# Second sweep of a two-layer kernel in three roles: attention, feed-forward net and mixture each of another batch

### What is the reference?

```python
h = _layernorm(x) * (1 + ca) + sa
x = x + ga * _L1_attn_ref(h, ...)
h = _layernorm(x) * (1 + cb) + sb
x = x + gb * _L1_ffn_ref(h, ...)

# _L1_attn_ref: 16 heads of 64, linear attention over 64 random features
attn_out = einsum('bnhd,hdo->bno', num / den[..., None], Wo)
out1 = _layernorm(x + attn_out, ln1_g, ln1_b)
ffn = jax.nn.elu(out1 @ W1 + b1) @ W2 + b2          # 128 -> 512 -> 128
return _layernorm(out1 + ffn, ln2_g, ln2_b)

# _L1_ffn_ref: a shared gated net and a mixture of 16 experts of 64, the best two of a token
shared = einsum('bls,ds->bld', silu(x @ sfc1.T) * (x @ sfc2.T), sfc3)
top_w, top_idx = top_k(einsum('bld,ed->ble', x, gate_w), 2)
dispatch = zeros((T, 16)).at[rows, top_idx].add(softmax(top_w))
moe = einsum('teh,te,edh->td', silu(einsum('td,ehd->teh', x, w1)), dispatch, w2)
return moe + shared
```

### What was edited?

A turn s serves three batches: attention of s, feed-forward net of s - 1, mixture of s - 2. The mixture's ten chunks stand one to a slot in slots 1 to 10, its gates in slot 0, its dispatch in slots 1 to 3. The feed-forward net's four chunks stand one to a slot in slots 1 to 4 (second product in 2 to 5), its norms in slots 6 to 10. The key values of batch s + 1 are made in slots 9 and 10. There is one more turn at the end, in which only the mixture of the last batch runs. For elu, ScalarE computes max(-x, 0) out of PSUM and then exp of its negative; VectorE's minimum is gone. The residual is kept in a second buffer for the mixture's turn, by one GpSimd copy a batch; the two gate rows have buffers of their own. The code that waits for a bank looks for the bank's last user over turns.

```diff
+        ATT, FEED, MOE, KEYS = 0, -1, -2, 1
+        XQ = {q + 1: q for q in range(NX)}
+        DOWN = {7: (0, 1), 8: (2, 3), 9: (4, 5), 10: (6, 7), 11: (8, 9)}
+        WF = {f + 1: f for f in range(FC)}
+        WD = {f + 2: f for f in range(FC)}
+        HALVES, NORM7 = 9, 10
-        XQ = {7: (0, 1), 8: (2, 3), 9: (4, 5), 10: (6, 7), 11: (8, 9)}
-        DOWN = {8: (0, 1), 9: (2, 3), 10: (4, 5), 11: (6, 7)}
-        NORM7, GATES, DISPATCH, HALVES = 6, 7, 8, 9
-        WF = {1: (0, 1), 2: (2, 3)}
-        WD = {2: (0, 1), 3: (2, 3)}
...
+            for s in range(-1, 3):
+                step(s)
+            with nc.Fori(3, NB - 1, engines=[eng.engine], hint_back_edge=True) as i:
+                step(i)
+            for s in range(NB - 1, NB + 2):
+                step(s)
...
 elu on ScalarE
-                    act.activation(vb[:, f % 2, :], bankD(f"w{f}")[:, :], ACT.Identity,
-                                   bias=b1c[:, f:f + 1]).then_inc(vb_ok.sem, 1)
-                    act.wait_ge(*em_ok(d, f + 1))
-                    act.activation(ee[:, f % 2, :], ee[:, f % 2, :], ACT.Exp).then_inc(ee_ok.sem, 1)
+                    act.activation(vb[:, f % 2, :], bankD(f"w{f}")[:, :], ACT.Identity, bias=b1c[:, f:f + 1])
+                    act.activation(ee[:, f % 2, :], bankD(f"w{f}")[:, :], ACT.Relu, scale=-1.0,
+                                   bias=nb1[:, f:f + 1]).then_inc(vb_ok.sem, 1)
+                    act.wait_ge(*vb_ok(d, f + 1))
+                    act.activation(ee[:, f % 2, :], ee[:, f % 2, :], ACT.Exp, scale=-1.0).then_inc(ee_ok.sem, 1)
...
 elu on VectorE
-                    dve.tensor_scalar(ee[:, f % 2, :], vb[:, f % 2, :], 0.0, None, ALU.min).then_inc(em_ok.sem, 1)
...
 a turn on TensorE, after
+                def step(s):
+                    c, d, e, n = roles(s)
+                    for slot in range(SLOTS):
                         if c is not None and slot < M:
+                            query(slot, c, "q", s)
+                        if slot == 0:
+                            if d is not None:
+                                freeD(pe, "turn5", s)
+                                norm_pe(pe, L5, bankD("turn5"), ident, d)
+                            if e is not None:
+                                logits(e, s)
+                        if c is not None and at_slot(slot, 4) is not None:
                             output(at_slot(slot, 4), c)
                         if c is not None and slot < M:
+                            query(slot, c, "d", s)
                         if c is not None and slot == 3:
                             residual(c)
+                        if d is not None and slot == NORM7:
+                            freeD(pe, "turn7", s)
+                            norm_pe(pe, L7, bankD("turn7"), ident, d)
+                        if e is not None and slot in XQ:
+                            hidden(XQ[slot], e, s)
                         if c is not None and at_slot(slot, 1) is not None:
+                            turn_features(at_slot(slot, 1), c, s)
+                        if e is not None and slot in XQ:
+                            factor(XQ[slot], e, s)
                         if c is not None and at_slot(slot, 2) is not None:
                             numerators(at_slot(slot, 2), c)
+                        if c is not None and at_slot(slot, 3) is not None:
+                            turn_quotient(at_slot(slot, 3), c, s)
                         if d is not None:
+                            if slot in WF:
+                                feed_first(WF[slot], d, s)
+                            if slot in WD:
+                                feed_second(WD[slot], d, e)
+                        if e is not None:
+                            if slot == 1:
+                                turn_dispatch(e, s)
+                            for q in DOWN.get(slot, ()):
+                                down(q, e, d)
+                        if n is not None:
+                            if slot == HALVES:
+                                value_sums(n, s)
+                            if slot == HALVES + 1:
+                                key_values(n, s)
...
 the end of a turn on VectorE, after the slots
+                    if c is not None:
+                        dve.wait_ge(*wo_ok(c, M))
+                        dve.wait_ge(*L5.turned(c, 0))
+                        norm_stats(dve, L5, attn, c, passed)
                     if n is not None:
                         keys(n)
+                    if c is not None:
+                        norm_apply(dve, L5, attn, c)
+                    if e is not None:
+                        dve.wait_ge(*mo(e, 1))
+                        dve.wait_ge(*ob_ok(e, 0))
+                        dve.wait_ge(*gab2_in(e, 16))
+                        dve.tensor_tensor(fo[:, :, :], ffn, mid(gab2[:, :], J), ALU.mult).then_inc(fin.sem, 1)
```

More of the change, by code:

```diff
@@ L1345, in sweep_two @@
         x2 = sb("x2s", [P, J, D])
-        gab = sb("gab", [P, 2, D])
+        gab = sb("gab", [P, D])
+        gab2 = sb("gab2", [P, D])
+        nb1 = sb("nb1", [P, FC])
         gg = sb("gg", [P, D])
@@ L1378, in sweep_two @@
             sem(n) for n in ("w2_in", "init2", "nmx_ok", "passed2", "w_high", "w_low"))
-        h3_in, kv_in, x2_in, gab_in, res_out = (sig(n, 16) for n in ("h3_in", "kv_in", "x2_in", "gab_in", "res_out"))
-        gab_in.per = 32
+        h3_in, kv_in, x2_in, gab_in, gab2_in, res_out = (
+            sig(n, 16) for n in ("h3_in", "kv_in", "x2_in", "gab_in", "gab2_in", "res_out"))
         L5, L6, L7 = (Norm(sb, sig, n, e) for n, e in (("n5", EPS_ENC), ("n6", EPS_ENC), ("n7", EPS_MOD)))
@@ L1408, in sweep_two @@
[L1408 to L1416, removed]
+        SLOTS = M + 4
+        ATT, FEED, MOE, KEYS = 0, -1, -2, 1
+        XQ = {q + 1: q for q in range(NX)}
@@ new lines, in sweep_two, with at_slot @@
+        DOWN = {7: (0, 1), 8: (2, 3), 9: (4, 5), 10: (6, 7), 11: (8, 9)}
+        WF = {f + 1: f for f in range(FC)}
+        WD = {f + 2: f for f in range(FC)}
+        HALVES, NORM7 = 9, 10
+        def at_slot(slot, lag):
+            return slot - lag if 0 <= slot - lag < M else None
+        orderC, orderD = [], [("turn5", FEED, L5.out, 1), ("lg", MOE, gidx, 1)]
+        for slot in range(SLOTS):
+            if slot < M:
+                orderC += [(f"q{slot}", ATT, qsq, slot + 1), (f"d{slot}", ATT, qu, slot + 1)]
+            if at_slot(slot, 1) is not None:
+                orderC += [(f"t{slot - 1}", ATT, qT_ok, slot)]
+            if at_slot(slot, 3) is not None:
+                orderC += [(f"a{slot - 3}", ATT, aT_ok, slot - 2)]
+            if slot == HALVES:
+                orderC += [("vs0", KEYS, evs_ok, 1), ("vs1", KEYS, evs_ok, 2)]
+            if slot == HALVES + 1:
+                orderC += [("kv0", KEYS, kvb_ok, 1), ("kv1", KEYS, kvb_ok, 1)]
+            if slot == NORM7:
+                orderD += [("turn7", FEED, L7.out, 1)]
+            if slot in XQ:
+                q = XQ[slot]
+                orderD += [(f"x{q}", MOE, sl_ok, q + 1), (f"y{q}", MOE, hm_ok, q + 1)]
+            if slot in WF:
+                orderD += [(f"w{WF[slot]}", FEED, vb_ok, WF[slot] + 1)]
+            if slot == 1:
+                orderD += [("dT", MOE, d_rem, 1)]
@@ L1418, in bank, with batch_at, make_ring @@
+        def batch_at(s, off):
+            if not isinstance(s, int):
+                return s + off if off >= 0 else s - (-off)
+            return s + off if 0 <= s + off < NB else None
+        def make_ring(order, first, size):
+            place = {name: n for n, (name, _, _, _) in enumerate(order)}
             def bank(name):
                 return banks[first + place[name] % size]
[L1421 to L1430, removed]
@@ L1454, in sweep, with free @@
-        def sweep(eng, step):
[L1457 to L1463, removed]
+            def free(pe, name, s):
+                at = place[name]
+                same = [u for n, u in enumerate(order) if n % size == at % size]
+                mine = [u for n, u in enumerate(order) if n % size == at % size and n < at]
+                for back, uses in ((0, mine), (1, same), (2, same)):
+                    for _, off, done, count in reversed(uses):
+                        batch = batch_at(s, off - back)
+                        if batch is not None:
+                            pe.wait_ge(*done(batch, count))
+                            return
@@ new lines, in make_ring, with roles @@
+            return bank, free
+        bankC, freeC = make_ring(orderC, 0, 2)
+        bankD, freeD = make_ring(orderD, 5, 2)
+        def roles(s):
+            return tuple(batch_at(s, off) for off in (ATT, FEED, MOE, KEYS))
+        def sweep(eng, step):
+            for s in range(-1, 3):
[4 more added lines that the diff above has]
+                step(s)
@@ L1478, in load_feed, with load_gate @@
                 def load_feed(d):
-                    sp.wait_ge(*x3_ok(d, 0))
```

(207 more changed lines are left out.)

104 lines of the change are left out of this document (49 added, 55 removed).

### Where does the old version spend its time?

How to read it: one execution, slowest core, us unless ns; L and a number is a source line. 1 busy time by engine, 2 the same in 40 slices (tenths; PEclk the granted TensorE clock), 3 DMA queues, 4 the chain that set the end, 5 groups by cost and what they waited for, 6 DMA issues and landing times. The chain is left out here.

```text
span 3627.6 us, 53483 instructions
## 1 busy us (share of the span) xinstructions
PE 2920.3 (81%) x15912; PEld 2143.3 (59%) x15912; DVE 2813.8 (78%) x4814; ACT 1952.1 (54%) x4744; POOL 888.7 (24%) x590
## 2 busy tenths in 40 slices
PE   2387889888988888888889867888888888888876
PEld 1164566556655665566556546666666666667665
DVE  3999999999999999999997246666666666666664
ACT  3466768676867686767675423333333333333332
POOL 0443333333333333333332000011111111111111
PEclk6588999999999999999999989999999999999998
DMA  2000000000000000000000020000000000000000
GB/s 103 8 4 14 17 19 3 19 16 19 3 19 19 16 3 19 19 16 3 16 17 17 12 74 10 17 16 16 16 16 16 16 16 16 16 16 16 16 8 11
DMA packets 49771, 64.31 MB, mean 18 GB/s; under 512 B 3584, under 2 KB 36416, under 8 KB 49184
## 3 DMA queue, kind: packets, MB, share of 16 engines
q1 hardware_dynamic: 47392, 54.93, 4.7%
q10 hardware_dynamic: 2304, 8.46, 0.6%
HBM read 41.78 MB, written 21.60 MB: 17 GB/s over the span
## 5 line engine op out<-in xcount | busy, mean ns | idle before, releaser
L789 POOL TENSOR_TENSOR acc<-acc,zz 128x1024 f32<-128x1024 f32 x256 | 608.4, 2376 | 1006.1 <-DVE h L1104 958.7
L1104 DVE TENSOR_TENSOR_SCAN h<-dec,u 128x1024 f32<-128x1024 f32 x256 | 585.4, 2287 | 13.2 <-issue 4.9
L918 PEld LDWEIGHTS bank<-one_sb,hid 128*128 128x128 f32 x4096 | 481.4, 193 | 30.9 <-issue 17.3
L918 PE MATMUL bank<-one_sb,hid 128*128 128x128 f32 x4096 | 483.3, 276 | 14.6 <-ACT hid L654 14.6
L866 PE MATMUL bank<-S,pick_sb 96*128 96x512 bf16 x512 | 209.4, 414 | 254.0 <-DVE zz L1116 141.0
L158 POOL TENSOR_SCALAR n_ve<-n_mv 128x4 f32<-128x4 f32 x96 | 54.4, 567 | 1360.2 <-DVE n_mv L141 1360.2
L622 ACT ACTIVATE dec<-dt,aneg 128x512 f32<-128x512 f32 (+1 forms) x512 | 341.4, 723 | 63.7 <-DVE h L1104 48.0
L1116 DVE TENSOR_TENSOR zz<-h,bank 128x1024 f32<-128x1024 f32 x256 | 312.5, 1221 | 10.5 <-PE bank L866 0.3
L866 PEld LDWEIGHTS bank<-S,pick_sb 96*128 96x128 bf16 x512 | 50.0, 98 | 447.5 <-DVE zz L1116 204.8
L1097 DVE TENSOR_TENSOR u<-dtx,bank 128x1024 f32<-128x1024 f32 x256 | 309.9, 1211 | 0.4 <-PE bank L866 0.3
L654 ACT ACTIVATE hid<-banks,one_sb 128x512 f32<-128x512 f32 x304 | 208.4, 691 | 106.5 <-PE bank L918 64.5
(11 more groups left out here) (265 smaller groups left out, 6975.8 us busy)
## 6 DMA issues: line engine op xcount, KB each, us to landing
kv_dram<-Gs ACTq DMA_DIRECT2D x16, 516.5 KB, 3.1
kvl<-kv_dram SPq DMA_DIRECT2D x16, 516.5 KB, 3.6
xs<-in_x SPq DMA_DIRECT2D x16, 256.0 KB, 2.8
x<-in_x SPq DMA_DIRECT2D x16, 256.0 KB, 2.9
x_dram<-x SPq DMA_DIRECT2D x16, 256.0 KB, 2.1
h_dram<-hT SPq DMA_DIRECT2D x16, 256.0 KB, 2.0
h<-h_dram SPq DMA_DIRECT2D x16, 256.0 KB, 2.6
x2s<-x_dram SPq DMA_DIRECT2D x16, 256.0 KB, 2.7
```

Of the source, the lines that this page charges most:

```text
L789: pool.tensor_tensor(acc[:, :, :], acc[:, :, :], zz[:, k % 2, :, :], ALU.add)\
L918: last = pe.matmul(bank1(f"down{e}")[:, j * D:(j + 1) * D], hid[:, e % 2, f, j * P:(j + 1) * P], w2[:, e, f, :], start=(f == 0), stop=(f = ...
L1104: dve.tensor_tensor_scan(h[:, :, :].rearrange("p g t -> p (g t)"), dec[:, k % 2, :, :].rearrange("p g t -> p (g t)"), u[:, :, :].rearrange ...
```

### How long did it take before?

| | |
|---|---|
| time, median of 3 runs | 3630.56 us (3628.31 to 3631.08) |
| the profiled execution | 3629.41 us, span 3627.6 us |
| TensorE matmul (PE) busy in the span | 2920.3 us, 81% |
| VectorE (DVE) busy | 2813.8 us, 78% |
| ScalarE (ACT) busy | 1952.1 us, 54% |
| GpSimd (POOL) busy | 888.7 us, 24% |
| mean granted TensorE clock | 0.926 of full speed |

### What was expected?

TensorE was taken to pace the second sweep, with about 15.9 us idle a turn. Sums of 1434 us before and 1285 us after gave about 145 us less, some 3485 us, shaded to 3500, between 3425 and 3600.

### Faster or slower?

Run time went down by 3.0%.

The changed kernel takes 3523.32 us (median of 4 runs, 3519.09 to 3525.58) against 3630.82 us for the kernel before: ratio 0.9702, 95% interval 0.9685 to 0.9719, or 107.5 us less.

A forecast was written before the change was run, and what follows sets the result against it.

The forecast's parts named there:

- The wait for silu: Mixture's hidden chunks on TensorE: 6.0 us idle a turn, mostly for VectorE's silu; spreading chunks beside attention would fill it.
- Takes the gates off the path: Mixture's gates would no longer stand between the third norm and the first chunk; no separate size given.
- the prediction's way to the other side: Rival: TensorE waits at each turn's edge and behind VectorE's gates; turn stays about 92 us, near 3650 us; slower 0.10.
- The turn: One turn of the second sweep, 90.9 us before the change, was to take 80 us after it.
- four short slots at some 4 us make 16: The new turn's four slots besides the eight attention slots: some 4 us each, 16 us together.
- The eight attention slots: Slots of the new turn with attention: eight at some 7.4 us each, 59 us together.
- The edge: Turn's edge, holding the gates and the first norm: 5 us of the new turn.
- The minimum: VectorE's minimum, 2.0 us a turn, dropped for a third ScalarE pass.
- The drain: End of the kernel: two last turns without attention at some 50 us each, instead of one of about 70; 30 us more.
- the turn without a mixture: Turn of batch 1, which loses its mixture under the change: some 65 us.
- The forecast's terms, 1434 and 1285 us: Sums before and after: 15 x 90.9 + 70 = 1434 us; 65 + 14 x 80 + 100 = 1285 us.

### Why was the prediction right in its direction and too large in its size?

The main cause of the 107.5 us is that each mixture chunk got a slot of its own, seven of the ten beside attention. TensorE's wait ahead of the hidden chunks fell from 6.0 to 0.1 us a turn, its idle time from 16.0 to 10.1 us, and the turn from 91.7 to 84.0 us. With the ten chunks back in pairs in slots 7 to 11 and the other parts of the change kept, the wait was 6.2 us, the idle time 17.5 us, the turn 92.2 us and the time 3643.8 us, slower than before. Not all of the 7.7 us a turn is idle time: TensorE's busy time fell from 75.7 to 73.9 us, and no run tells why; some 0.3 us of it is that the last of the 13 turns after makes no key values.

- **The wait for silu, "in slots where little or no attention is left to fill the wait": half of this reason was wrong.** The prediction held that chunks gain because attention fills their wait. With pairs beside attention, in slots 3 to 7, the kernel took 3687.2 us, and the wait grew to 8.5 us a turn: VectorE comes to silu behind attention's steps, and TensorE takes its products in order, so that a wait for a bank holds up attention's products behind it. The hidden product waits 0.1 us where the last user of its bank stands a slot earlier. In slots 1 to 4, where the feed-forward product takes the bank of the same slot's chunk, the wait for silu came back, 5.0 us a turn. The filling also goes the other way: single chunks fill attention's own waits. Ahead of attention's products behind the query they were 3.2 us a turn before, 5.6 with the pairs in slots 7 to 11, and 0.7 after. Pairs with attention's products between their two chunks were not tried.
- **"Takes the gates off the path": missed.** They left the path from third norm to first chunk, but now stand on VectorE ahead of the first silu. In the turn looked at, TensorE waited 3.68 us for it in slot 1 and, behind the dispatch, 1.22 us in slot 2, at a granted clock of 0.79 and 0.86; the three first slots took 27.1 us. So the prediction's way to the other side, waits at the turn's edge and behind the gates, was there (2.2 us a turn at the edge), but did not undo the gain.
- **The turn: 80 us predicted, 84.0 measured; the mis-sized term is "four short slots at some 4 us make 16".** Slots 8 to 11 took 21.6 us, with TensorE busy for 21.3 of them: down products, the last hidden chunks, attention's last chunks, value sums and key values are work, and no reordering takes them away. The eight attention slots took 59.7 us where 59 were forecast, but that is luck in part: slots 0 to 2 took 9.0 us each on average, slots 3 to 7 only 6.5, where 7.4 were forecast for all. The edge took 2.2 us where 5 were forecast.
- **The minimum: the 2.0 us a turn were listed, but as no term of the sum.** Its worth depends on what stands behind it. Moved alone in the kernel before it gave 9 us; an unused minimum added ahead of silu in the changed kernel cost 47 us, 3.1 us a turn for 1.7 us of VectorE. Of these 3.1 us TensorE idled 0.8 and took 2.3 longer over the same products, at a mean granted clock of 0.91 instead of 0.93.
- **The drain: right.** The two last turns took 98.2 us (100 forecast), and the turn without a mixture 63.5 us (TensorE's first query at 2183.45 to that of the next turn at 2246.95; 65 forecast).

The sum with the measured terms: before 15 x 91.7 + 70 = 1446 us, after 63.5 + 14 x 84.0 + 98.2 = 1338 us, 108 us less. The forecast's terms, 1434 and 1285 us, differ by 149 us; the prediction called that about 145 and shaded it to 131. Where the key values stand makes no gain: with them put back to the turn's end alone the changed kernel took 3514 us.

### What carries over to other kernels?

When a product, an activation and an elementwise step go round through a small ring of banks, give each round trip as much other work of TensorE between two uses of a bank as it lasts; other work placed behind the waiting product is no filling, since it waits with it. Look at the waits of the other work too: what is spread can fill them. Before you book a stretch as short, add up the products that stay in it. After such a move look again at which steps of VectorE now stand ahead of the one that TensorE waits for.

### What was not expected of the hardware?

A TensorE with less idle time ran at a lower mean clock: 0.93 of full speed in the 13 turns after, with 10.1 us idle a turn, against 0.96 in the 13 before, with 16.0. In the turn shown, slots 0 to 2 have granted clocks of 0.76, 0.79 and 0.86, slots 3 to 11 of 1.00. Ahead of the 3.68 us wait in slot 1 the products start 0.23 us apart (2.4 GHz), behind it 0.43 us apart (1.2 GHz), and later in slot 2 again 0.23 us. Behind the 2.19 us wait at the edge the slow pace does not come at once: the second and third product still start 0.24 us apart, and 0.43 us is first seen at the end of slot 0, behind another 0.47 us of idle time and a group of short products. The Trainium skill, "TensorE: Matmul & The Clock Gate", section "What's actually happening", has the clock throttled by default and released by activity; the fall behind the 3.68 us wait and the return while products run agree. Products at the lower level take nearly twice as long, so that an unused minimum of 0.42 us could cost more than itself: with four of them a turn TensorE was busy 2.3 us a turn longer for the same products. That its idle time now lies in few places, and the clock falls there, is a reading of one turn; no run tests it.
